# Third phase's attention outputs gathered into columns by on-chip transfers and normalised there; row maxima split on GpSimd and turned in bf16

**Profile.** The page is one execution under the profiler, slowest core; times in us unless marked ns, Lnnn a source line. Parts: engine busy times, 40 slices in busy tenths (PEclk is TensorE's granted clock), DMA queues, the critical chain, the costliest instruction groups (busy, mean ns, idle before and its releaser), DMA issues. The chain is left out here.

```text
span 2159.1 us, 47196 instructions
## 1 busy us (share of the span) xinstructions
PE 2006.9 (93%) x16753; PEld 1043.3 (48%) x16753; DVE 1770.7 (82%) x3160; ACT 1464.9 (68%) x3202; POOL 1211.7 (56%) x1306
## 2 busy tenths in 40 slices
PE   5999996899999999999999999965999999999976
PEld 3666662345444444544444444432445454545444
DVE  6777773798888988888988889867899999998544
ACT  5776651677677777777776777741777877787751
POOL 4554534466876667866668766411555555555510
PEclk9999995999999999999999999985999999999998
DMA  3000000000000000000000000002121212212085
GB/s 84 7 2 2 2 2 17 1 1 0 0 0 0 0 0 0 0 0 0 0 0 0 0 0 1 1 5 73 51 69 56 63 60 59 67 53 67 22 243 191
DMA packets 69568, 64.62 MB, mean 30 GB/s; under 512 B 9153, under 2 KB 59938, under 8 KB 69410
## 3 DMA queue, kind: packets, MB, share of 16 engines
q1 hardware_dynamic: 68498, 61.70, 9.7%
q10 hardware_dynamic: 912, 0.79, 0.1%
HBM read 44.90 MB, written 17.56 MB: 29 GB/s over the span
## 5 line engine op out<-in xcount | busy, mean ns | idle before, releaser
L737 POOL TENSOR_TENSOR b_vprod<-b_xvg,b_wv 128x1280 f32<-128x1280 f32 x124 | 321.7, 2615 | 219.5 <-DVE b_wv L1034 215.9
L1777 DVE TENSOR_REDUCE c_nmax<-banks 128x2 f32<-128x1024 f32 (+3 forms) x512 | 390.8, 813 | 26.9 <-PE banks L1627 24.5
L773 ACT ACTIVATE b_prob<-banks,b_nmax 128x512 f32<-128x512 f32 x512 | 348.8, 699 | 51.4 <-DVE b_nmax L1005 51.3
L1005 DVE TENSOR_REDUCE b_nmax<-banks 128x2 f32<-128x1024 f32 x256 | 305.5, 1219 | 63.9 <-PE banks L892 48.3
L1440 POOL TENSOR_SCALAR_AFFINE_SELECT c_ex<-c_ex 128x256 f32<-128x256 f32 x512 | 201.8, 407 | 258.5 <-ACT c_ex L1514 207.7
L784 ACT ACTIVATE b_probT<-banks 128x512 f32<-128x512 f32 x512 | 281.2, 614 | 73.2 <-PE banks L902 73.2
L1514 ACT ACTIVATE c_ex<-banks 128x512 f32<-128x512 f32 x512 | 277.9, 594 | 73.8 <-PE banks L1642 70.4
L902 PEld LDWEIGHTS banks<-ident,b_prob 128*128 128x128 f32 x2048 | 224.8, 141 | 170.4 <-ACT b_probT L784 118.7
L902 PE MATMUL banks<-ident,b_prob 128*128 128x128 f32 x2048 | 276.3, 278 | 5.7 <-ACT b_probT L784 5.6
L913 PE MATMUL banks<-b_probT,b_v 128*64 128x512 f32 x1024 | 275.5, 617 | 0.8 <-issue 0.8
L892 PE MATMUL banks<-b_k,b_q 64*128 64x512 f32 x1024 | 267.6, 633 | 4.7 <-ACT b_prob L773 4.0
(11 more groups left out here) (265 smaller groups left out, 3557.7 us busy)
## 6 DMA issues: line engine op xcount, KB each, us to landing
d_w<-in_L_ffn_w SPq DMA_DIRECT2D x12, 1024.0 KB, 14.9
c_stack<-c_parts SPq DMA_DIRECT2D x186, 64.0 KB, 2.0
c_k<-c_stack SPq DMA_DIRECT2D x124, 96.0 KB
c_q<-c_stack SPq DMA_DIRECT2D x64, 96.0 KB
x<-in_L_attn_x SPq DMA_DIRECT2D x16, 256.0 KB, 2.8
early_w<-in_L_ffn_w SPq DMA_DIRECT2D x4, 1024.0 KB, 16.2
out<-x SPq DMA_DIRECT2D x16, 256.0 KB, 3.7
c_q<-c_shifts SPq DMA_DIRECT2D x64, 12.0 KB
```

Of the source, the lines that this page charges most:

```text
L737: own.ran(nc.gpsimd.tensor_tensor(vprod[:, heads], xvg[:, i, 0:VC].rearrange("p (a e k) -> p a e k", a=1, e=E).to_broadcast([P, H // 2, E, ...
L773: nc.scalar.activation(prob[:, par, hh, i, :], PS[:, 2 * (i % 2) + hh, :], ACT.Exp, bias=nmax[:, par, i, hh:hh + 1], accum_out=den[:, h + ...
L1005: nc.vector.tensor_reduce(nmax[:, pr % 2, i, :], PS[:, 2 * (i % 2):2 * (i % 2) + 2, :], AX.X, ALU.max, negate=True).then_inc(max_ready, 1)
L1777: last = nc.vector.tensor_reduce(nmax[:, hf, t, hh:hh + 2], PS[:, buf:buf + 2, c0:c0 + (t + 1) * P], AX.X, ALU.max, negate=True)
```

**Timings so far.**

| what | value |
|---|---|
| time, median of 3 executions | 2159.65 us (2157.82 to 2162.29) |
| profiled execution | 2160.81 us, span 2159.1 us, granted TensorE clock 0.962 |
| busy over the span | TensorE 93%, VectorE 82%, ScalarE 68%, GpSimd 56% |
| third phase | from about 1500 us to about 2050 us of the span |
| a step of the third phase (from one transfer of a batch's `c1` maxima to the next batch's, at 1764.42, 1799.32 and 1834.49 us) | 34.9 and 35.2 us |
| third phase, 1700 to 1800 us | granted clock 1.00, ScalarE 79.16 us busy, GpSimd 55.57 us |

**Task.**

```python
def _L1_attn_ref(x, wq, wk, wv, wo, head_dirs, scale):
    H = 16
    b, t, c = x.shape
    h = head_dirs.shape[0]
    hd = c // h
    q3 = (x @ wq).reshape(b, t, h, 3).transpose(0, 2, 1, 3)
    k3 = (x @ wk).reshape(b, t, h, 3).transpose(0, 2, 1, 3)
    v = (x @ wv).reshape(b, t, h, hd).transpose(0, 2, 1, 3)
    q_on_dir = jnp.einsum('bhtd,hd->bht', q3, head_dirs)
    k_on_dir = jnp.einsum('bhtd,hd->bht', k3, head_dirs)
    dot_scores = jnp.einsum('bhtd,bhsd->bhts', q3, k3) * scale
    geo_bias = q_on_dir[..., :, None] * k_on_dir[..., None, :]
    scores = dot_scores + geo_bias
    causal = jnp.tril(jnp.ones((t, t), dtype=bool))
    scores = jnp.where(causal, scores, -jnp.inf)
    attn = jax.nn.softmax(scores, axis=-1)
    out = jnp.einsum('bhts,bhsd->bhtd', attn, v)
    out = out.transpose(0, 2, 1, 3).reshape(b, t, c)
    return out @ wo
...
x = x + _L1_attn_ref(_layernorm(x, axis=-1), L1_attn_wq, L1_attn_wk, L1_attn_wv, L1_attn_wo, L1_attn_head_dirs, L1_attn_scale)
```

**Patch.** The four turns of outputs back to rows, the turn of the normalised rows and the small reciprocals are gone. Instead the value matrix has a column of ones eight times, so that each head's sum appears in eight partitions; after each group of four heads, ScalarE's copy of bank 6 is spread by eight small transfers on chip (8 partitions x 2 KB each) into two tiles in which channel c lies in partition c: `whole` with the unnormalised outputs and `total` with the sums. VectorE takes one reciprocal of `total` and one product of 128x512 a batch, at pair 3 of the next step, and `out` moves from pair 3 to pair 4. The row maxima are now split into three bf16 parts by GpSimd before they are turned (four operations of 128x32 a half), TensorE turns all 24 rows at once by a bf16 matmul with the identity, ScalarE copies them, and they go from there to the stacked queries without a stop in DRAM. The `c_oT` copy is double-buffered.

Two hunks that only rename names, semaphores and a batch's number are left out.

```diff
--- before.py
+++ after.py
@@ -1231,13 +1231,8 @@
             us[2 * p + late].append(name)
         if 0 <= n < B:
             put(0, 1, "c1")
-            put(4, 0, "back0")
-            put(6, 1, "back1")
         if 1 <= n <= B:
-            put(0, 0, "back2")
-            put(2, 0, "back3")
-            put(2, 1, "turn")
-            put(3, 1, "out")
+            put(4, 0, "out")
         if n + 1 < B:
             put(4, 1, "c0")
         if n + 2 < B:
...
@@ -1299,11 +1293,13 @@
         k1, k2 = sb("k1", [P, 2, SETS, S], BF16), sb("k2", [P, 2, SETS, S], BF16)
         v_next, v = sb("v_next", [P, T, H, HD]), sb("v", [P, 2, T, H, VW])
         nmax = sb("nmax", [P, 2, T, HALF])
-        cparts, crest = sb("cparts", [P, 3, S], BF16), sb("crest", [P, S])
+        ident_b = sb("ident_b", [P, P], BF16)
+        split, split_rest = sb("split", [P, 2, T, 2, 3, HALF // 2], BF16), sb("split_rest", [P, T, 2, HALF // 2])
+        shifts = sb("shifts", [3 * HALF, 2, S], BF16)
         ex = sb("ex", [P, HALF, EX])
-        oT = sb("oT", [P, S])
-        rz = sb("rz", [P, T, NG])
-        att, attT = sb("att", [P, T, C]), sb("attT", [P, S])
+        oT = sb("oT", [P, 2, S])
+        whole, total = sb("whole", [P, 2, S]), sb("total", [P, 2, S])
+        attT = sb("attT", [P, S])
 
         w_first, ones_ready = sem("w_first"), sem("ones_ready")
         w_loaded, w4_ready, consts_ready = sem("w_loaded"), sem("w4_ready"), sem("consts_ready")
...
@@ -1369,15 +1366,23 @@
                                      stack[b, a, 2 * s0 + g:2 * s1:2].rearrange("s r n -> r s n")
                                      ).then_inc(qk_loaded[hf], 16)
 
-            def move_c(b, par, hf):
-
-                sp.wait_ge(c_part2, b * 2 + hf + 1)
-                sp.wait_ge(c_part3, b * 2 + hf + 1)
-                sp.dma_start(shifts[b, hf].rearrange("a h n -> h a n"), cparts[0:HALF, :, :]).then_inc(c_written, 16)
-                sp.wait_ge(c_written, b * 32 + (hf + 1) * 16)
+            def move_out(b, gr):
+
+                sp.wait_ge(oT_ready, b * GROUPS + gr + 1)
+                if b >= 2:
+                    sp.wait_ge(attT_ready, b - 1)
+                for dst, row in ((whole, 0), (total, HD)):
+                    for g in range(NG):
+                        at = (gr * NG + g) * HD
+                        sp.dma_start(dst[at:at + HD, b % 2, :],
+                                     oT[g * VW + row:g * VW + row + HD, gr % 2, :]).then_inc(o_moved[gr % 2], 16)
+
+            def move_c(b, par, hf, taken):
+
+                sp.wait_ge(misc_taken, taken)
                 for g in range(2):
                     sp.dma_start(q[g * GR + ROWS:g * GR + ROWS + 3, par, hf * SETS // 2:(hf + 1) * SETS // 2, :],
-                                 shifts[b, hf, :, g:HALF:2, :]).then_inc(c_loaded[hf], 16)
+                                 shifts[g * 3 * HALF // 2:(g + 1) * 3 * HALF // 2, hf, :]).then_inc(c_loaded[hf], 16)
 
             for dst, src in ((wq3[:, :, :], Wq.rearrange("c (h d) -> c h d", d=3)),
                              (wk3[:, :, :], Wk.rearrange("c (h d) -> c h d", d=3)),
@@ -1396,16 +1401,25 @@
 
             def step(n, kind):
                 if 0 <= kind < B:
-                    move_c(n, kind % 2, 1)
+                    move_c(n, kind % 2, 1, use_of(n, kind, "c1") + 1)
+                if 1 <= kind:
+                    move_out(n - 1, GROUPS - 1)
                 if kind == B - 1:
                     early.load(sp)
                 if kind + 2 < B:
                     if kind == -1:
                         sp.wait_ge(keys_filled, 6)
                     write_stack(n + 2, (0, 1))
+                if 0 <= kind < B:
+                    move_out(n, 0)
+                if kind + 2 < B:
                     load_qk(n + 2, kind % 2, 0, TABLES)
+                if 0 <= kind < B:
+                    move_out(n, 1)
                 if kind + 1 < B:
-                    move_c(n + 1, (kind + 1) % 2, 0)
+                    move_c(n + 1, (kind + 1) % 2, 0, use_of(n, kind, "c0") + 1)
+                if 0 <= kind < B:
+                    move_out(n, 2)
                 if kind + 2 < B:
                     load_qk(n + 2, kind % 2, 1, TABLES)
 
@@ -1453,20 +1467,29 @@
                 nc.gpsimd.tensor_tensor(parts[:, 2, :], rest[:, :], parts[:, 1, :],
                                         ALU.subtract).then_inc(part3_ready, 1)
 
-            def c_parts(b, hf, taken):
-
-                pool.wait_ge(misc_taken, taken).then_inc(pool_passed, 1)
-                nc.gpsimd.tensor_copy(cparts[0:HALF, 1, :], crest[0:HALF, :]).then_inc(c_part2, 1)
-                pool.wait_ge(c_part2, b * 2 + hf + 1)
-                nc.gpsimd.tensor_tensor(cparts[0:HALF, 2, :], crest[0:HALF, :], cparts[0:HALF, 1, :],
-                                        ALU.subtract).then_inc(c_part3, 1)
+            def split_maxima(b, hf):
+
+                pool.wait_ge(max_done, b * FILLS + (hf + 1) * (FILLS // 2)).then_inc(pool_passed, 1)
+                if b > 0:
+                    pool.wait_ge(c_loaded[hf], b * 32).then_inc(pool_passed, 1)
+                whole = nmax[:, hf, :, :].rearrange("p t (s g) -> p t g s", g=2)
+                nc.gpsimd.tensor_copy(split[:, hf, :, :, 0, :], whole).then_inc(split1, 1)
+                pool.wait_ge(split1, 2 * b + hf + 1)
+                nc.gpsimd.tensor_tensor(split_rest[:, :, :, :], whole, split[:, hf, :, :, 0, :],
+                                        ALU.subtract).then_inc(split_rest_ready, 1)
+                pool.wait_ge(split_rest_ready, 2 * b + hf + 1)
+                nc.gpsimd.tensor_copy(split[:, hf, :, :, 1, :], split_rest[:, :, :, :]).then_inc(split2, 1)
+                pool.wait_ge(split2, 2 * b + hf + 1)
+                nc.gpsimd.tensor_tensor(split[:, hf, :, :, 2, :], split_rest[:, :, :, :], split[:, hf, :, :, 1, :],
+                                        ALU.subtract).then_inc(split3, 1)
 
             ln(0)
             own.ran(nc.gpsimd.memset(pick[:, :, :], 0.0))
             own.ran(nc.gpsimd.memset(mask_ts[:, :, :], 0.0))
             own.ran(nc.gpsimd.memset(v[:, :, :, :, :], 0.0))
             own.sync()
-            own.only(nc.gpsimd.memset(v[:, :, :, :, HD:HD + 1], 1.0))
+            own.only(nc.gpsimd.tensor_copy(ident_b[:, :], ident[:, :]))
+            own.only(nc.gpsimd.memset(v[:, :, :, :, HD:2 * HD], 1.0))
             for g in range(2):
                 rows = slice(g * GR, (g + 1) * GR)
 
@@ -1483,18 +1506,18 @@
 
             def step(n, kind):
                 for p in range(PAIRS):
+                    if p == 0 and 0 <= kind < B:
+                        split_maxima(n, 1)
+                    if p == 4 and kind + 1 < B:
+                        split_maxima(n + 1, 0)
                     if 0 <= kind < B:
                         causal(n, p)
-                    if p == 1 and 0 <= kind < B:
-                        c_parts(n, 1, use_of(n, kind, "c1") + 1)
                     if p == 3 and 0 <= kind and kind + 1 < B:
                         place_v(n + 1, (kind + 1) % 2, misc_base(n, kind))
                     if p == 2 and kind + 2 < B:
                         third_part(n + 2)
                     if p == 1 and kind + 3 < B:
                         ln(n + 3)
-                    if p == 5 and kind + 1 < B:
-                        c_parts(n + 1, 0, use_of(n, kind, "c0") + 1)
                 if 1 <= kind < B:
                     gate_deviation(n, n - 1)
 
@@ -1520,12 +1543,14 @@
 
             def take_out(b, gr):
                 act.wait_ge(in_out, b * GROUPS + gr + 1)
-                nc.scalar.activation(oT[:, :], PS[:, OUTB, :], ACT.Copy).then_inc(oT_ready, 1)
+                if 2 * b + gr // 2 > 0:
+                    act.wait_ge(o_moved[gr % 2], (2 * b + gr // 2) * 2 * NG * 16)
+                nc.scalar.activation(oT[:, gr % 2, :], PS[:, OUTB, :], ACT.Copy).then_inc(oT_ready, 1)
 
             def run_use(name, b, m):
-                if name in ("xnT", "turn"):
+                if name == "xnT":
                     act.wait_ge(in_misc, m + 1)
-                    nc.scalar.activation((xnT if name == "xnT" else attT)[:, :], misc, ACT.Copy).then_inc(misc_taken, 1)
+                    nc.scalar.activation(xnT[:, :], misc, ACT.Copy).then_inc(misc_taken, 1)
                 elif name == "proj":
                     act.wait_ge(in_misc, m + 1)
                     if not (isinstance(b, int) and b == 0):
@@ -1538,11 +1563,11 @@
                     nc.scalar.activation(v_next[:, :, :, :].rearrange("p t h g -> p (t h g)"), misc,
                                          ACT.Copy).then_inc(misc_taken, 1)
                 elif name in ("c0", "c1"):
-                    n = b * 2 + int(name[1])
+                    hf = int(name[1])
                     act.wait_ge(in_misc, m + 1)
-                    if not (isinstance(b, int) and b == 0 and name == "c0"):
-                        act.wait_ge(c_written, n * 16)
```

(62 more changed lines are left out.)

**After the run.** Change in run time: +5.7%.

The changed kernel takes 2281.47 us (median of 4 executions, 2278.72 to 2286.08) against 2158.74 us (4 executions): the ratio is 1.0568, 95% interval 1.0555 to 1.0582. It is slower by some 120 us; its profiled span is 2277.0 us.

The account below looks back on a forecast made before the run. It took TensorE and VectorE, going in step through two-deep score banks, to bound the third phase at about 35 us a step; 16 steps falling to 34.2 us give 13: 2159.65 - 13 + 4 = 2151 us, range 2128 to 2195.

Parts of the forecast that it names:

- At 0.27 us a transfer the queue's path is 34 us long, no longer than the step.: SyncE's queue, third phase: 32 more transfers cost 8.6 us a step; path about 34 us, so the step falls to 34.2.
- Half of the 32 transfers stand on the path.: SyncE's queue: half the new transfers stand between the stack writes and the shifts the next batch's second scores need.
- The way to the other side: Rival: new transfers cost 0.5 to 0.64 us each, queue sets 38 us or more a step, about 2205 us; slower 0.37.
- Twenty fewer transposes make TensorE 3.3 us lighter.: TensorE, third phase: twenty transposes removed, about 53 us over the phase or 3.3 us a step.
- The reciprocal takes about 3.4 us, with its product 4.1 to 4.3 us, and TensorE waits for it.: VectorE, each step: one undivided piece of 4.1 to 4.3 us; TensorE's waiting gives back 2.5 of 3.3 us.
- The phase's end loses 4 us.: End of third phase: the last group goes through a transfer and the long reciprocal, losing some 4 us.
- The maxima's half, counted in with VectorE's savings.: VectorE, each step: two subtractions of 0.669 us removed, counted within 3.5 us of savings.

**Why the kernel became slower, and where the prediction went wrong.**

**The cause.** SyncE's queue sets the step of the third phase. The change adds 32 transfers of 8 partitions a step, and each takes 0.62 to 0.75 us to issue, 21.7 us in one step. With the twelve stack writes (7.6 us), the twelve loads (4.8 us), the four moves of the maxima (3.1 us) and two short waits (2.9 us), the queue's issues and waits fill 41 us of a step that took 35 us before, and so thirteen steps take 41.71 us each instead of 34.96 us: 88 of the 120 us. With all transfers kept and the long reciprocal cut from 3.35 to 0.25 us the step stayed at 41.87 us. With the same bytes in 8 transfers a step instead of 32 it fell to 38.54 us, and the kernel from 2281.5 to 2225.8 us. This is the main cause.

The Trainium skill, "DMA: Bandwidth & Descriptors", section "Rules for kernel authors", says to coalesce many small transfers into a large one. The runs agree for the issue time: one transfer of 32 partitions x 2 KB took 0.56 to 0.59 us to issue (medians of the outputs and of the sums), one of 8 partitions x 2 KB 0.63 us.

**A second bound lies 3 us below it.** Once the queue is relieved by the wide transfers, VectorE's reciprocal holds the step at 38.54 us. With it cut to 16 columns as well the step is 34.74 us and the kernel takes 2164.0 us, against 2159.5 us for the kernel before. So of some 120 us, 56 go with the queue alone, 62 more with the reciprocal's length, and the two overlap: cutting the reciprocal alone brought 11 us (one execution), because the queue still held the step. Not all of this is the reciprocal's own length: behind TensorE's standstill the granted clock fell. In the steps between 1590 and 1990 us, 38.9 us with the whole reciprocal and 34.7 to 34.8 us with the cut one, reciprocal and product took 2.8 us less when cut, and the stretch from the next score fill to the next reciprocal 1.4 us less (33.9 and 32.5 us). With the whole reciprocal and twenty needless products on TensorE in the standstill the clock stayed at 1.00 and this stretch took 32.4 us too, but the products held the fill back by 1.45 us, so the kernel's time stayed (2226.5 against 2225.8 us). Of the reciprocal's cost about 1.4 to 1.5 us a step are thus the clock's. In four pieces in four places, instead of undivided in one, the reciprocal cost 2.5 us a step instead of 3.8: mostly its amount counts, and less that it is undivided.

**The phase's end** gives the remaining 32 us. In the last full step the queue issues the early weights of the next phase, four of them a megabyte each, from 2147.89 to 2160.4 us, and the outputs of the last batch's first group stand behind them; the last pieces are issued until 2186.5 us, VectorE waits 27.4 us for them, and the last sum into x comes at 2194.26 us:

```profile
2187.95 3.35 DVE L1827 RECIPROCAL c_total<-c_total 128x512 f32<-128x512 f32 x1 [27.40 <-DMA c_total<-c_oT]
```

The same stretch, 96 us before, was 113 us with the wide transfers, 118 us with the narrow ones and the reciprocal cut, and 102 us with both, all with the weights still ahead of the last groups. So the weights' order by itself, with queue and VectorE relieved, costs at most 6 us. An order with the weights behind the outputs was not tried, and how much they cost together with the narrow transfers stays open.

Point by point:

- *At 0.27 us a transfer the queue's path is 34 us long, no longer than the step.* This is the step that failed and gave the forecast its direction. The 0.27 us came from a transfer of 8 partitions as well, but into DRAM with three rows of 1 KB a partition. The new ones stay in on-chip memory, one row of 2 KB a partition, and take 0.63 us. Within that profile the issue times already ran from 0.27 to 0.7 us with no order by size: the 12 KB loads of the maxima took 0.70 us, the 96 KB loads 0.38 us, the 64 KB stack writes 0.59 us (medians). One matching number of partitions was no ground for taking the lowest. The 34 us themselves were given without a working. Added up over the whole step, the queue before issued for 16.8 us; with 8.6 us for 32 transfers at 0.27 us and the 3.0 us of waits measured in the changed kernel that makes an estimate of 28 us, well under the step. In the changed kernel it is 38.2 us of issue and 3.0 us of waits (means of the thirteen steps).
- *Half of the 32 transfers stand on the path.* The way to the other side was named, 38 us a step and 2205 us at 0.5 to 0.64 us each, and its time was too low even so. Only a stretch between two events was summed. The queue serves all 32, and its own sum per step is the bound: about 17 us of issue as before, 21 us more, and the waits.
- *Twenty fewer transposes make TensorE 3.3 us lighter.* The work was removed, but it was not worth time. With queue and reciprocal both relieved the step is 34.74 us; with only the maxima's half of the change, which keeps the sixteen turns of the sums and the four of the rows, it is 34.75 us. TensorE's 99.87% busy counted matmuls under way, and the engine was not the bound: without the transposes it was busy for 93.7 of 100 us in the same step, and its weight loads waited 49 us in 300 us for the row maxima instead of 23 us. What does set the 34.7 us was not tested.
- *The reciprocal takes about 3.4 us, with its product 4.1 to 4.3 us, and TensorE waits for it.* Right: 3.35 and 0.69 us, and a standstill of 3.15 us of TensorE where pieces come in time, 6.2 us where VectorE waits 2.9 us for them first. Its cost, taken as 2.5 us a step, was 3.8 us once the queue was relieved, with no saving to set against it; the low clock behind the standstill, about 1.4 to 1.5 us a step, was not in the sum.
- *The phase's end loses 4 us.* It lost 32 us: 17 us with the wide transfers, 22 us with the reciprocal cut, 6 us with both. What was mis-sized here is thus for the most part the same as in the steps, the issuing of narrow transfers and the long reciprocal; the early weights ahead of the last groups were left out of account as well.
- *The maxima's half, counted in with VectorE's savings.* By itself it makes the kernel 0.24% faster (2154.9 us) and the step 0.2 us shorter, with 1.34 us a step off VectorE: work taken off VectorE there hardly counts, while 3.1 us more of reciprocal, undivided between two row maxima, cost 3.8 us a step.

**What to carry to other kernels.**

Before a change that adds many small transfers, add up the issue times of the whole queue over one period, old and new, and compare the sum with the period; a queue without gaps is a bound like a busy engine, though no busy share shows it. Take the issue time from a transfer of the same route and shape, and if the profile has none, from the dearest of the near ones. An engine near 100% busy in a chain of handshakes isn't shown to be the bound until its removed work shortens the step; and when one bound is lifted, look for the next a few microseconds below before counting the gain. When an experiment leaves the time unchanged, look in its trace whether it did nothing or did two things that cancel, as the products in the standstill did.

**What the runs showed of the hardware.**

- Issue time on SyncE's queue did not follow the bytes: it was 0.63 us for 16 KB (8 partitions x 2 KB, within on-chip memory), 0.56 to 0.59 us for 64 KB (32 partitions x 2 KB, the same route), 0.265 us for 24 KB (8 partitions x 3 x 1 KB, from on-chip memory to DRAM), 0.70 us for 12 KB from DRAM into three partitions and 0.75 us for the same from on-chip memory. Shape and route differ among these; which of the two decides, and what in it, was not tested. The Trainium skill, "Perfetto Trace Analysis", section "DMA Instruction — HWDGE (DVE, Sync)", says that the profiled time of such an instruction ends when the sequencer is free again and leaves out the data's movement. The trace agrees: in the kernel with wide transfers an issue took 0.56 to 0.59 us, and from issue to landing it was 2.0 us (medians).
- After TensorE had stood still for 3.15 us the granted clock was 0.58 and 0.73 in the next two windows of 5 us, so each was in part at 1.2 GHz and in part at 2.4 GHz, and 1.00 after. A group of eight products 128x512 with the exponentials that began in the first of these windows took 1.93 us, and 1.06 us at a clock of 1.00. The stretch from the fill behind the gap to the next reciprocal took 33.9 us, against 32.4 us where needless products in the gap kept the clock at 1.00: the low clock cost about 1.5 us a step. The kernel's time did not show it (2226.5 against 2225.8 us), since the products outlasted the gap by as much.
- GpSimd's subtraction took 0.254 us for 128x32 and 1.15 us for 8x512: with the same total of 4096 elements, sixteen times as many in a partition took 4.5 times as long.
